# A gated recurrent layer with a feed-forward branch: first weight loads on two queues, and the last tile's output products between its gates

**Profiler page.** One profiled execution on the slowest core, in us unless ns is written; L12 is line 12 of the kernel. 1 busy time (PEld: TensorE's weight loads), 2 busy tenths in 40 slices (PEclk: granted clock), 3 DMA queues, 4 the chain that ended last, 5 costly groups with the idle time before them and its releaser, 6 DMA issues.

```text
span 746.2 us, 9938 instructions
## 1 busy us (share of the span) xinstructions
PE 722.7 (97%) x3190; PEld 594.9 (80%) x3190; DVE 533.7 (72%) x901; ACT 241.0 (32%) x403; POOL 23.1 (3%) x38
## 2 busy tenths in 40 slices
PE   5889999999999999999999999999999999999995
PEld 5767888888888888888888888888888888888884
DVE  4459867687686777768677776767777676867656
ACT  2334332333323233242422423233232323333330
POOL 3100000000000000000000000000000000000000
PEclk8789999999999999999999999999999999999998
DMA  8821532516253161634416153341625324160502
GB/s 197 197 58 57 114 112 45 126 57 134 91 109 116 27 137 60 127 98 91 122 28 142 67 120 105 77 111 41 147 74 114 111 60 112 53 144 25 113 0 58
DMA packets 115136, 70.49 MB, mean 94 GB/s; under 512 B 7345, under 2 KB 106161, under 8 KB 115121
## 3 DMA queue, kind: packets, MB, share of 16 engines
q1 hardware_dynamic: 113872, 69.77, 38.9%
q10 hardware_dynamic: 1088, 0.52, 0.2%
q0 software_dynamic: 160, 0.01, 0.0%
HBM read 37.77 MB, written 16.78 MB: 73 GB/s over the span
## 4 chain that ended last, share of the span: by engine, by line
PE 91%; DVE 2%; issue 0%; ACT 0%
PE pj L760 91%; DVE y L634 0%; DVE yT_half L631 0%; DVE x_tok L464 0%; DVE h L570 0%; DVE zh L557 0%; DVE y L644 0%; DVE y L648 0%; DVE gate L600 0%; ACT gate L416 0%; ACT z L382 0%; DVE wh_lo L503 0%; DVE w_lo L509 0%; ACT a L383 0%; PE tp L816 0%
## 5 line engine op out<-in xcount | busy, mean ns | idle before, releaser
L557 DVE SCALAR_TENSOR_TENSOR zh<-pj,bias,z 128x512 f32<-128x512 f32 x64 | 48.1, 751 | 121.7 <-PE pj L760 107.1
L382 ACT ACTIVATE z<-pj,bias 128x512 f32<-128x512 f32 x64 | 44.0, 688 | 251.1 <-PE pj L760 251.1
L760 PE MATMUL pj<-xT_hi,wh_hi 128*128 128x512 f32 (+1 forms) x260 | 103.2, 397 | 5.9 <-DVE wh_lo L503 5.9
L760 PE MATMUL pj<-xT_lo,wh_hi 128*128 128x512 f32 (+1 forms) x260 | 102.5, 394 | 0.0
L760 PE MATMUL pj<-xT_hi,wz_hi 128*128 128x512 f32 (+1 forms) x260 | 102.2, 393 | 0.0
L760 PE MATMUL pj<-xT_lo,wz_hi 128*128 128x512 f32 (+1 forms) x260 | 101.6, 391 | 0.0
L760 PE MATMUL pj<-xT_hi,wh_lo 128*128 128x512 f32 (+1 forms) x260 | 101.6, 391 | 0.0
L760 PE MATMUL pj<-h_hi,wg_hi 128*128 128x512 f32 x256 | 100.9, 394 | 0.0
L760 PE MATMUL pj<-xT_hi,wz_lo 128*128 128x512 f32 (+1 forms) x260 | 100.6, 387 | 0.0
L760 PE MATMUL pj<-h_lo,wg_hi 128*128 128x512 f32 x256 | 100.4, 392 | 0.0
L760 PE MATMUL pj<-h_hi,wg_lo 128*128 128x512 f32 x256 | 99.4, 388 | 0.0
(11 more groups left out here) (92 smaller groups left out, 1131.0 us busy)
## 6 DMA issues: line engine op xcount, KB each, us to landing
x_q<-in_L_attn_x_dram SPq DMA_DIRECT2D x64, 256.0 KB, 5.0
x_tok<-in_L_attn_x_dram SPq DMA_DIRECT2D x15, 1024.0 KB, 5.2
xn_q<-x_tok SPq DMA_DIRECT2D x240, 64.0 KB, 2.1
out_dram<-y SPq DMA_DIRECT2D x60, 256.0 KB, 4.6
x_tok<-in_L_attn_x_dram SPq DMA_DIRECT2D x4, 256.0 KB, 4.2
gate<-in_L_attn_W_g_dram SPq DMA_DIRECT2D x4, 256.0 KB, 8.0
wz_in<-in_L_attn_W_zf_dram SPq DMA_DIRECT2D x4, 128.0 KB, 4.2
wz_in<-in_L_attn_W_zs_dram SPq DMA_DIRECT2D x4, 128.0 KB, 4.6
```

Of the source, the lines that this page charges most:

```text
L382: act.activation(z[:, c % 2, :], u[:, :], ACT.Sigmoid, bias=bias[:, c:c + 1]).then_inc(z_a_ready, 1)
L557: dve.scalar_tensor_tensor(zh[:, c % 2, :], pj_bank(Z_H + 2 * c + 1)[:, :], bias[:, K + c:K + c + 1], z[:, c % 2, :], ALU.add, ALU.mult).t ...
L760: mm = pe.matmul(dst, st, mv, start=(i == 0 and j == 0), stop=end)
```

**Starting point.**

| | before |
|---|---|
| median of 3 runs, us | 747.57 (745.96 to 748.32) |
| profiled execution, us | 747.94 |
| its span, us | 746.2 |
| TensorE matmul (PE) busy, us | 722.7 (97%) |
| VectorE (DVE) busy, us | 533.7 (72%) |
| ScalarE (ACT) busy, us | 241.0 (32%) |
| DMA, mean | 94 GB/s |

**Reference program.**

```python
z   = sigmoid(xn @ [W_zf | W_zs] + b_z)         # 512 x 512
ht  = xn @ [W_hf | W_hs] + b_h                  # 512 x 512
h_t = (1 - z_t) * h_{t-1} + z_t * ht_t          # a scan over the tokens
recurrent = sigmoid(h @ W_g + b_g) * h          # 512 x 512
ffn = relu(xn @ Ws1)**2 @ Ws2                   # 512 -> 256 -> 512
    + routed                                    # probabilities are truncated to integers
```

**Change tried.** At the start, the loads of x's first four slices and of the z and h weights are issued from two queues, SyncE's and ScalarE's: slices 0 and 1 and the partition quarters 0 and 1 on one, slices 2 and 3 and quarters 2 and 3 on the other. The load of the next tile of x comes before that of the feed-forward weights. VectorE takes all four slices of x ahead of most weight work and makes the low parts of chunk c + 1 of z and of h ahead of the gating of chunk c. The number of filler transposes on TensorE between the slices changes.

```diff
-            for s in range(SB - 1):
+            for s in range(2):
                 sp.dma_start(x_tok[:, s, :], x_v[:, s, :]).then_inc(x0_loaded[s], 16)
-            load_rows(sp, wz_in[:, :, 0:DF], w_zf, w_loaded["z"])
-            load_rows(sp, wz_in[:, :, DF:D], w_zs, w_loaded["z"])
-            sp.dma_start(x_tok[:, SB - 1, :], x_v[:, SB - 1, :]).then_inc(x0_loaded[SB - 1], 16)
-            load_rows(sp, wh_in[:, :, 0:DF], w_hf, w_loaded["h"])
-            load_rows(sp, wh_in[:, :, DF:D], w_hs, w_loaded["h"])
-            load_rows(sp, w1_in, w_s1, w_loaded["w1"])
+            load_rows(sp, wz_in[:, :, 0:DF], w_zf, w_loaded["z"], (0, 1))
+            load_rows(sp, wz_in[:, :, DF:D], w_zs, w_loaded["z"], (0, 1))
+            load_rows(sp, wh_in[:, :, 0:DF], w_hf, w_loaded["h"], (0, 1))
+            load_rows(sp, wh_in[:, :, DF:D], w_hs, w_loaded["h"], (0, 1))
             sp.wait_ge(xn_ready, SB)
             sp.dma_start(x_tok[:, :, :], x_v[:, SB:2 * SB, :]).then_inc(x_loaded, 16)
+            load_rows(sp, w1_in, w_s1, w_loaded["w1"])
             load_rows(sp, wg_in, w_g, w_loaded["g"])
...
         def _(act):
+            for s in range(2, SB):
+                act.dma_start(x_tok[:, s, :], x_v[:, s, :]).then_inc(x0_loaded[s], 16)
+            load_rows(act, wz_in[:, :, 0:DF], w_zf, w_loaded["z"], (2, 3))
+            load_rows(act, wz_in[:, :, DF:D], w_zs, w_loaded["z"], (2, 3))
+            load_rows(act, wh_in[:, :, 0:DF], w_hf, w_loaded["h"], (2, 3))
+            load_rows(act, wh_in[:, :, DF:D], w_hs, w_loaded["h"], (2, 3))
             act.preload_act_table(ACT.Sigmoid)
...
             split_hi("z", 0, loads=2 * NQ)
+            x0T_hi_part(2)
             split_hi("h", 0, loads=2 * NQ)
-            x0T_hi_part(2)
             x0T_hi_part(3)
...
                 for c in range(K):
                     if first and c < 3:
                         split_lo("z", c + 1)
+                        split_lo("h", c + 1)
                     if first and c == 3:
                         split_lo_w1(0)
+                        split_lo_w1(1)
                     dve.wait_ge(z_a_ready, 2 * (K * t + c) + 1)
...
-                    if first and c < 3:
-                        split_lo("h", c + 1)
                     if first and c == 3:
-                        split_lo_w1(1)
                         split_lo("g", 0)
...
             x0T_lo_part(0)
-            x0T_lo_part(1)
-            split_lo("z", 0)
             x0_stats(3)
             x0_apply(2)
+            x0T_lo_part(1)
+            x0_apply(3)
+            split_lo("z", 0)
+            x0T_lo_part(2)
             split_lo("h", 0)
-            x0_apply(3)
+            x0T_lo_part(3)
             dve.wait_ge(bias_loaded, 16 * 5)
...
-            keep_busy(28)
-            for s in range(SB):
+            keep_busy(24)
+            for s, filler in enumerate((8, 14, 6, 4)):
...
-                keep_busy(6)
+                keep_busy(filler)
```

```diff
-                if last:
-                    pe.wait_ge(z_a_ready, 2 * (K * t + 2) + 2)
-                    gate_product(0)
...
-                    for half in range(2):
-                        tok = slice(half * (TOK // 2), (half + 1) * (TOK // 2))
-                        for m in range(K):
...
-                            out_product(m, last_bank(half, m), tok)
-                    return
...
-                out_product(3)
+                if not last:
+                    out_product(3)
+                else:
+                    for half in range(2):
+                        if half:
+                            pe.wait_ge(bound_step, 5)
+                        out_product(3, last_bank(half), half_tokens(half))
...
+                    turn_gated(0)
+                    turn_gated(1)
+                    turn_out(0)
+                    turn_gated(2)
+                    turn_out(1)
+                    turn_gated(3)
+                    turn_out(2)
                     for half in range(2):
-                        for m in range(K):
-                            turn_half(m, half)
+                        turn_out_half(half)
                     return
```

More of the change, by code:

```diff
@@ L105, in minlstm_gated_moe_kernel @@
         y = sb("y", [P, G, P])
-        yT_half = sb("yT_half", [P, 2, G // 2, Q])
+        yT = sb("yT", [P, 2, G, Q])
         wg_in = gate[:, :, :]
@@ L194, in minlstm_gated_moe_kernel, with load_rows @@
         fb_y = y[:, :, :].rearrange("p (s a) b -> p s (a b)", s=SB)
-        def load_rows(eng, dst, w, semaphore):
+        def load_rows(eng, dst, w, semaphore, quarters=range(4)):
             rows = w.rearrange("(q j r) f -> q r j f", q=NQ, j=K)
-            for q in range(NQ):
+            for q in quarters:
                 eng.dma_start(dst[q * Q:(q + 1) * Q, :, :], rows[q]).then_inc(semaphore, 16)
@@ L219, in feats, with half_groups, half_tokens, last_bank @@
             return slice(m * Q, (m + 1) * Q)
[L221 to L227, removed]
+        LAST_HALVES = (PU, PU + 1)
+        def half_groups(half):
+            return slice(half * (G // 2), (half + 1) * (G // 2))
+        def half_tokens(half):
+            return slice(half * (TOK // 2), (half + 1) * (TOK // 2))
+        def last_bank(half):
+            return tp[1] if half else pj_bank(OUT[K - 1])
         block = ctx.enter_context(nc.Block())
@@ L283, in _ @@
             for half in range(2):
-                sp.wait_ge(y_ready, K * (NT - 1) + (half + 1) * K)
+                sp.wait_ge(y_ready, K * (NT - 1) + K + half)
+                g = half_groups(half)
                 for q in range(2):
-                    g = slice(half * (G // 2), (half + 1) * (G // 2))
                     sp.dma_start(out_quad[q, :, (NT - 1) * G:NT * G, :][:, g, :],
@@ L373, in one_tile @@
                 first = isinstance(t, int) and t == 0
-                gate_order, _ = out_order(last)
                 for c in range(K):
@@ L410, in one_tile @@
                 for m in range(K):
-                    act.wait_ge(products_done, PU * t + gate_order[m] + 1)
+                    act.wait_ge(products_done, PU * t + GATE[m] + 1)
                     if m == 0:
@@ L422, in one_tile @@
                     for half in range(2):
-                        act.wait_ge(y_ready, K * t + (half + 1) * K)
+                        act.wait_ge(y_ready, K * t + K + half)
+                        g = half_groups(half)
                         for q in range(2, NQ):
-                            g = slice(half * (G // 2), (half + 1) * (G // 2))
                             act.dma_start(out_quad[q, :, (NT - 1) * G:NT * G, :][:, g, :],
@@ L547, in one_tile @@
                 first = isinstance(t, int) and t == 0
-                _, out_index = out_order(last)
                 for c in range(K):
@@ L602, in plus_ffn @@
                 def plus_ffn(m):
-                    dve.wait_ge(products_done, PU * t + out_index[m] + 1)
+                    dve.wait_ge(products_done, PU * t + OUT[m] + 1)
                     dve.wait_ge(gated_ready, K * t + m + 1)
@@ L624, in next_x, with turn_gated @@
                             xT_lo_part(t + 1, k)
-                def turn_half(m, half):
-                    g = slice(half * (G // 2), (half + 1) * (G // 2))
-                    tok = slice(half * (TOK // 2), (half + 1) * (TOK // 2))
[L630 to L634, removed]
+                def turn_gated(m):
+                    gated(m)
+                    dve.wait_ge(gated_ready, K * t + m + 1)
+                    if m == 0:
+                        dve.wait_ge(y_stored, 16 * NQ * t)
+                    dve.transpose(y[:, :, feats(m)], gate[:, m, :].rearrange("p (g r) -> p g r", r=Q)).then_inc(y_turned, 1)
+                    if m == 0:
+                        dve.wait_ge(xq_loaded, 16 * NQ * (t + 1))
+                    dve.wait_ge(y_turned, K * t + m + 1)
+                    dve.tensor_tensor(y[:, :, feats(m)], y[:, :, feats(m)], x_q[:, :, feats(m)], ALU.add).then_inc(plus_x_ready, 1)
@@ new lines, in turn_out, with turn_out_half @@
+                def turn_out(m):
+                    dve.wait_ge(products_done, PU * t + OUT[m] + 1)
+                    dve.transpose(yT[:, m % 2, :, :], pj_bank(OUT[m])[:, :].rearrange("p (g r) -> p g r", r=Q)).then_inc(out_turned, 1)
+                    dve.wait_ge(out_turned, m + 1)
+                    dve.wait_ge(plus_x_ready, m + 1)
+                    dve.tensor_tensor(y[:, :, feats(m)], y[:, :, feats(m)], yT[:, m % 2, :, :], ALU.add).then_inc(y_ready, 1)
+                def turn_out_half(half):
+                    m = K - 1
+                    dve.wait_ge(products_done, PU * t + LAST_HALVES[half])
+                    if half == 0:
+                        dve.wait_ge(y_ready, K * t + 2)
+                    dve.transpose(yT[:, m % 2, half_groups(half), :],
+                                  last_bank(half)[:, half_tokens(half)].rearrange("p (g r) -> p g r", r=Q)).then_inc(out_turned, 1)
```

(16 more changed lines are left out.)

**Effect.** The edit saved 2.6% of the run time.

| | before | after |
|---|---|---|
| median, us | 746.77 (4 runs) | 727.64 (727.45 to 727.82, 4 runs) |
| ratio to before, 95% interval | | 0.9742 (0.9727 to 0.9758) |
| span of the profiled execution, us | 746.2 | 725.7 |
| TensorE busy, us | 722.7 (97%) | 715.2 (99%) |
| VectorE busy, us | 533.7 | 532.1 |

What follows compares the result with a forecast made beforehand. The prediction took TensorE as the bound. Its terms, 5.4 (waits) + 3.4 (clock) - 0.8 (new waits) + 5 (start) + 0.4 (end) = 13.4 us, turn 747.6 into about 734 us, between 730 and 739.

Steps and rivals of the forecast that it cites:

- two waits of 3.03 and 2.37 us: At 34.52 and 44.26, TensorE waits for low parts VectorE makes late; both should go, gaining 5.4 us.
- the lowered clock behind each: After each long TensorE wait, 24 matmuls take 7.36 us at clock 0.77; removing both dips gains 3.4 us.
- 0.8 us for new waits: Deducted for new short TensorE waits, since VectorE's list per chunk is nearly as long as a chunk's products.
- the size of the earlier start: At the start, chunk 0 ends near 23.5 instead of 28.57, a gain of 5 us.
- 1 to 2 us earlier, at about 16: Arrival of W_h at the start, with as many bytes as before but on two queues; split and low part cost 1.3 us.
- the old speed for the 36 of 48 matmuls: The three quarters of chunk 0 left after W_h take three quarters of the old 7.3 us, 5.5.
- the last tile: At the end, VectorE has fewer adds after the last product but stores overlap more; gain 0.4 us.
- The way to a slower kernel: At the start, crowded queues land x and W_h after 17.38, clock falls, last tile stalls; about 752 us, slower's chance 0.03.

**Why the prediction named the right places and fell short of the size.**

The prediction was 734 us, between 730 and 739; measured were 727.64. The outcome has one cause in two equal halves: TensorE, which is the bound of the whole kernel, waited in the first 60 us for operands, slices of x and low parts of weights, and ran at a lowered clock behind the waits; these waits were 13.3 us in all and are 0.3 now. The first half is VectorE's order. With the low parts of h and of the first feed-forward weight put back behind the scan and the layer norm, the kernel took 737.45 instead of 727.64 us; the kernel before with that part alone took 737.35 instead of 747.06. The second half is the start. With all first loads on one queue again the kernel took 6.0 us more, and with the third and fourth slices of x again behind the low parts of the z and h weights 3.7 us more.

Point by point:

- The prediction said that TensorE's two waits of 3.03 and 2.37 us for low parts of W_h would go, with the lowered clock behind each (1.7 us twice), less 0.8 us for new waits: 8.0 us. Measured were 9.7 to 9.8. The mechanism was right. Left out were two short waits of 0.55 and 0.56 us, for low parts of W_h and of the first feed-forward weight, which the same reordering removed, and the new waits came to 0.3 us, not 0.8. A wait that moves with its cause has to be counted with the two large ones.
- **The step that failed is the size of the earlier start.** The prediction had W_h, whose high part was split off at 17.38 before, arrive "1 to 2 us earlier, at about 16", because it "moves as many bytes as before, now on two queues", and took the old speed for the 36 of 48 matmuls that were then left of chunk 0, the first products: chunk 0 would end near 23.5, a gain of 5 us. (Its own terms, 16 + 1.3 + 5.5, give 22.8, a gain of 5.8.) It ended at 18.24, a gain of 10.3. W_h was split at 12.64, and its low part was done just when TensorE came to need it, at 14.05; so TensorE did not wait, its clock stayed at 1.00, and the 36 matmuls left took 4.2 us, not 5.5.
- The bytes were the same, but the rate was not. From 6 to 10 us the kernel before moved 229 GB/s and the changed one 304. The argument from bytes took the rate as given. The DMA engines' busy share would not have shown the difference: it was 1.11 and 1.13 in those stretches.
- It is not the second queue as such. With the weights divided by columns, so that both queues write the same 32 partitions at a time, two queues moved 222 GB/s, W_h was split at 15.88, and the kernel took 732.37 us. So the 16 of the prediction fits two queues that write the same partitions; what it missed is which partitions are written at a time. In the change one queue writes in the lower half of the partitions while the other writes in the upper half. That it has to be the halves, and not any two different quarters, is not shown, as no run loaded two quarters of one half at once. The Trainium skill, "SBUF — State Buffer", section "Door 1: The DMA port swizzle (why [64,N] ≈ [32,N])", says that partitions 0 to 31 reach eight of the sixteen ports for transfers, that 0 to 63 reach the same eight, and that 64 to 127 reach the other eight. By that each queue here has its own eight; the rates agree, but no run shows the ports themselves. The Trainium skill, "DMA: Bandwidth & Descriptors", section "Rules for kernel authors", says of two transfers to disjoint partition halves that they serialize, since they share the same DMA engines, and advises one transfer over 128 partitions. For the loads of this kernel, which cover 32 partitions each, the measurement says otherwise and decides: 304 against 222 to 236 GB/s. One transfer over 128 partitions was not tried.
- The start needed both parts. Without the new order, the fourth slice of x was normalised at 14.02 instead of 11.07 and the first product started at 15.47 instead of 12.55, although W_h came early (12.75); with all first loads on one queue, the products began at 13.20 and then TensorE stood 2.97 us for the low part of W_h.
- For the last tile the prediction gave 0.4 us, on the ground that VectorE has fewer adds after the last product but the stores overlap more. With the old last tile the time was 727.66, so it is nothing: VectorE's last add comes 0.9 us earlier, and the last stores take about half a microsecond longer each.
- The way to a slower kernel that the prediction named, two queues that crowd each other, did not come about: the changed start moves more bytes per second.

That VectorE's fuller list would make a low part late again, for which the prediction allowed the 0.8 us, is seen at one place: TensorE waits 0.29 us at 24.19 for z's low part of chunk 2, which VectorE makes behind the scan and the aggregation of the next tile's statistics.

Not tried by themselves were the numbers of filler transposes and the later load of the first feed-forward weight. The two parts of the start that were undone account for 6.0 + 3.7 = 9.7 us, and the kernel before with the low parts ahead alone, which has the whole old start (and the old last tile, worth nothing), took 9.7 us more than the changed one, so by this sum little is left for them. The rest of the change does reach the loads, though: with all first loads on one queue again, W_h was split at 16.41, 1 us ahead of the 17.38 of the kernel before. Which part of it brings that 1 us is not shown.

**What to carry to other kernels.**

When the first loads set the start, look at what rate they reach and which partitions they write at a time, not only at how many bytes there are or how busy the DMA engines look. A wait of TensorE of 2 to 3 us is to be priced with the slower stretch behind it, which here cost about 2 to 3 us more (3.9 us behind two such waits, 2.9 behind another), and so is its removal. Where one engine prepares operands for the next stage, put that work ahead of whatever in its list isn't needed by then, and check in the trace that the list still fits into one stage.

**What the runs showed of the hardware.**

- A DMA busy share of 1.11 to 1.15 stood for 222, 229, 236 and 304 GB/s in the same stretch, 6 to 10 us, of four kernels. Here the share did not tell how fast the bytes moved.
- In that stretch loads of 32 partitions each moved 236 GB/s from one queue and 222 from two that wrote the same quarter; from two queues, one in each half of the partitions, they moved 304.
- The granted clock fell to 0.50 behind an idle time of 2.97 us (all first loads on one queue), and 36 matmuls took 7.1 instead of 4.2 us. Behind the idle times of 3.03 and 2.37 us in the kernel before it was 0.77 over the next 7.5 us. Behind idle times of 0.29 to 0.56 us, and behind one of 1.95 us (the old start order on two queues), it stayed at 1.00. The Trainium skill, "TensorE: Matmul & The Clock Gate", section "Part 1: The HAM clock gate", gives two levels, 1.2 and 2.4 GHz, chosen by how busy TensorE has been; the rows agree, with 1.00 or 0.50 in a stretch that has only one of them.
